# A decoder layer on one core: two raw attention outputs, constants shared by two stages, and empty expert rows written by copies from two other queues

## The chip, the cores and the metric

One core of a Trainium2 chip runs the whole program: a matrix engine (TensorE, PE in the rows), three compute engines (VectorE or DVE, ScalarE or ACT, GpSimd or POOL), SyncE (SP), which only issues transfers, and 16 DMA engines that all queues share. The metric is the device time of one execution in microseconds (us). Times within one execution are counted from the start of its span.

## The reference

A post-norm decoder layer in float32, 32 batches of 100 tokens of width 256, in three stages:

```python
x = layernorm(x + attn(x, WQ, WK, WV_down, WV_up))
x = layernorm(x + xattn(x, ctx, mask, q_w, q_b, kv_w, kv_b, proj_w, proj_b))   # 16 heads of 16, 361 context rows
x = layernorm(x + ffn(x, router_w, gate_w, up_w, down_w))
# ffn: each token goes to one of 8 experts (argmax of the router);
# expert e gives  down[e] @ (silu(gate[e] @ x) * (up[e] @ x)),  inner width 704
```

## The kernel before

Each stage is one block: five lists of instructions, one for each engine, in an order written out by hand, with semaphores between them. A block ends when every engine has drained; only then does the next block start on any engine.

`cross_attention` walks over the batches as a pipeline. In its position b TensorE works on the scores of batch b, the weighted sums of batches b-1 and b-2, and the projection of batch b-3. Each engine has a `position(b)` that lists its steps, and a step for a batch that does not exist is left out. For batch n, the sums over the values gather in one PSUM bank, `o_ps`; `raw_out` copies them with ScalarE to `o_raw`; SP carries the softmax sums in it to another layout (`sums_over`); VectorE inverts them (`invert`); SP takes the inverses to DRAM and back, spread over partitions (`inverses_away`, `inverses_back`); GpSimd multiplies (`scale`, semaphore `o_normed`); TensorE projects (`project`); VectorE adds the residual and normalizes; TensorE and VectorE route each token to an expert and find its row; GpSimd scatters the 100 token rows into the DRAM tensor `sorted` (`scatter`, semaphores `x2_out`), which has room for 3328 rows per expert. `tally` holds the next free row of each expert. On TensorE's list, `project(b - 3)` stands ahead of `attend(b - 2, 3)` in one position. At position 0 SP also fills an idle region at the end of `sorted` with empty rows (zeros, and a token number that is out of bounds). Weights of the experts' gate and up projections are loaded during this stage (`fetch`); only the last slice has to wait, since its place in SBUF holds small tensors of cross-attention, among them a matrix of ones.

SP's list ends with a wait for `x2_out`, so that all token rows have landed when the block ends.

`experts` first needs, for each expert, the number of its tiles of 128 rows. SP loads six constants, TensorE sums `tally` over the partitions with a matrix of ones (`counted`), VectorE makes the row numbers that follow each expert's last token (`fill_of`, one per partition) and then, in some twenty small steps, the table of tiles: the first row (`row_of`) and the expert (`expert_of`) of each of 32 tiles. A tile takes 128 rows, so an expert's last tile reaches past its tokens: GpSimd scatters 128 empty rows behind each expert's last token, one indirect DMA for each expert, from an SBUF tensor of zeros. SP waits for the table (`rows_ready`) and for the eight scatters (`filled`), then loads tiles (`load`: read the row number into a register, issue the DMA), two ahead of the tile in work. ScalarE issues the last gate/up slice, the down weights of experts 0 to 3, copies the first transposed tile to SBUF (`turned_tile(0, 0)`), and issues the down weights of experts 4 to 7.

TensorE transposes a tile (`turn`, L1256), multiplies it with the gate and up weights (`gate_up`, L1267), transposes the hidden tile (L1278) and multiplies with the down weights (`down`, L1290), which needs all down weights (`dn_in`).

Of the kernel before, what the change touches and what calls it, by code (L numbers as in the profile page):

```python
# [13 lines left out]
F32 = mybir.dt.float32  # L14
# [430 lines left out]
def cross_attention(nc, io, mem):  # L445
# [6 lines left out]
    with ExitStack() as ctx:  # L452
# [8 lines left out]
        ident = sb("b_ident", [128, 128])  # L461
# [4 lines left out]
        wp, v_bias = sb("b_wp", [128, 4, E]), sb("b_v_bias", [128, 4, D2 + 1])  # L466
# [16 lines left out]
        o_raw, inv, o_T = sb("b_o_raw", [128, 4 * S]), mem["inv_o"][:, 0, :], mem["inv_o"][:, 1, :]  # L483
# [14 lines left out]
        x2_out = [sem(f"b_x2_out{p}") for p in range(2)]  # L498
# [23 lines left out]
        def live(n):  # L522
# [3 lines left out]
        early = ((ident[:, :], io["ident"]), (q_raw, io["q_w"]), (q_bias_raw[:, :], io["q_b"]), (k_bias[:, :], io["k_b"]))  # L526
        late = ((wp[:, :, :], io["p_w"]), (earlier, io["earlier"]), (ones, io["ones"][:, 0:S]),
                (number[:, :], io["number"]), (tally[:, :], io["tally"]), (rank[:, :], io["rank"]), (router[:, :, :], io["router"]))
# [20 lines left out]
        def _(sp):  # L549
# [45 lines left out]
            def sums_over(n):  # L595

                if live(n):
                    sp.wait_ge(o_evac, n + 1)
                    wait(sp, inv_ready, n)
                    sp.dma_start(sums[:, :], o_raw[D2:128:32, :].rearrange("q (r c) -> q r c", r=16)).then_inc(sums_in, 16)  # L600
# [66 lines left out]
            for p in range(2):  # L667
                sp.wait_ge(x2_out[p], 16 * (B // 2))

        @block.gpsimd  # L670
        def _(pool):
            def context_lo(n):
                if live(n):
                    pool.wait_ge(c_hi_made, n + 1)
                    wait(pool, v_ready, 3 * (n - 1))
                    pool.tensor_tensor(c_lo[:, n % 2], c_T[:, :, :], raw(c_hi[:, n % 2]), ALU.subtract).then_inc(c_split, 1)  # L676

            def scale(n):
                if live(n):
                    pool.wait_ge(inv_in, 16 * n + 16)  # L680
                    wait(pool, y_ready, n)
                    pool.tensor_tensor(o_T, o_raw[:, :], inv, ALU.mult).then_inc(o_normed, 1)  # L682

            def scatter(n):
                if live(n):
                    pool.wait_ge(slot_steps, 4 * n + 3)
                    pool.indirect_dma_start(out=io["sorted"], out_offset=bass.IndirectOffsetOnAxis(ap=slot_of[:, n % 2:n % 2 + 1], axis=0),
                                            in_=y[:, n % 2, :], in_offset=None).then_inc(x2_out[n % 2], 16)

            def inverse_root(n):  # L690
                if live(n):
                    pool.wait_ge(var_ready, n + 1)
                    pool.tensor_tensor(rstd[:, :], veps[:, :], half[:, :], ALU.pow).then_inc(rstd_ready, 1)

# [198 lines left out]
        def _(act):  # L893
# [46 lines left out]
            def raw_out(n):  # L940
                if live(n):
                    act.wait_ge(attended, 4 * n + 4)
                    wait(act, o_normed, n)
                    act.activation(o_raw[:, :], o_ps[:, 0:4 * S], ACT.Copy).then_inc(o_evac, 1)
# [175 lines left out]
def experts(nc, io, mem):  # L1120
# [8 lines left out]
    with ExitStack() as ctx:  # L1129
# [6 lines left out]
        ident = sb("c_ident", [128, 128])  # L1136
        ones = sb("c_ones", [S, 128])
        full, tile_no = sb("c_full", [1, CT]), sb("c_tile_no", [1, NT])
        region, lane = sb("c_region", [128, X]), sb("c_lane", [128, 1])
# [8 lines left out]
        fill_f, fill_of = sb("c_fill_f", [128, X]), sb("c_fill_of", [128, X], U32)  # L1148
        zeros = sb("c_zeros", [128, E + 1])
# [11 lines left out]
        ones_in, consts_in, dn_in, half_set = (sem(n) for n in ("c_ones_in", "c_consts_in", "c_dn_in", "c_half_set"))  # L1161
        counted, math, fill_ready, experts_ready, rows_ready = (sem(n) for n in (
            "c_counted", "c_math", "c_fill_ready", "c_experts_ready", "c_rows_ready"))
        filled = sem("c_filled")
        tile_in, out_out = [sem(f"c_tile_in{q}") for q in range(4)], [sem(f"c_out_out{p}") for p in range(2)]
# [23 lines left out]
        @block.sync  # L1189
        def _(sp):  # L1190
            sp.dma_start(ones[:, :], io["ones"]).then_inc(ones_in, 16)
            for dst, src in ((lane[:, :], io["lane"]), (region[:, :], io["region"]),
                             (full[:, :], io["full"]), (tile_no[:, :], io["tile_no"]), (ident[:, :], io["ident"])):
                sp.dma_start(dst, src).then_inc(consts_in, 16)  # L1194

            def load(j, q):
                if live(j):
                    row = sp.value_load(row_of[0:1, bass.ds(j, 1)], min_val=0, max_val=(X * ROOM + IDLE * SLOTS) - SLOTS)  # L1198
                    wait(sp, added, j - 3)
                    sp.dma_start(x_tile[:, q, :], io["sorted"][bass.ds(row, SLOTS), :]).then_inc(tile_in[q], 16)  # L1200

            def position(j, q):
                load(j + 2, (q + 2) % 4)

            sp.wait_ge(rows_ready, 1)
            sp.wait_ge(filled, 16 * X)
            for j in range(2):
                load(j, j)
            run(sp, position)
            for p in range(2):  # L1210
                sp.wait_ge(out_out[p], 16 * (NT // 2))

        @block.gpsimd
        def _(pool):
# [4 lines left out]
            pool.memset(zeros[:, :], 0.0).then_inc(half_set, 1)  # L1219
            pool.wait_ge(half_set, 3)  # L1220
            pool.memset(zeros[:, E:E + 1], float(B * S)).then_inc(half_set, 1)
            pool.wait_ge(half_set, 4)
            pool.wait_ge(fill_ready, 1)

            for x in range(X):
                pool.indirect_dma_start(out=io["sorted"], out_offset=bass.IndirectOffsetOnAxis(ap=fill_of[:, x:x + 1], axis=0),  # L1226
                                        in_=zeros[:, :], in_offset=None).then_inc(filled, 16)

# [16 lines left out]
        def _(pe):  # L1245
            pe.wait_ge(ones_in, 16)
            pe.matmul(count_ps[:, 0:X], ones[:, :], tally[:, :], start=True, stop=True).then_inc(counted, 1)
# [4 lines left out]
            def turn(j, q):  # L1252
                pe.wait_ge(tile_in[q], 4 * (j - q + 4))
                wait(pe, xT_evac, j)
                for k in range(KE):
                    last = pe.transpose(xT_ps[:, SLOTS * k:SLOTS * k + SLOTS], x_tile[:, q, 128 * k:128 * k + 128], ident[:, :])  # L1256
# [15 lines left out]
            def turn_hidden(j, p):  # L1272
# [3 lines left out]
                for c in range(FC):  # L1276
                    n = min(128, FF - 128 * c)
                    last = pe.transpose(hT_ps[c // 4][0:n, SLOTS * (c % 4):SLOTS * (c % 4) + SLOTS],  # L1278
                                        hidden[:, p, 128 * c:128 * c + n], ident[:, :])
# [25 lines left out]
            pe.wait_ge(consts_in, 16 * 5)  # L1305
# [7 lines left out]
        def _(act):  # L1313
# [21 lines left out]
            act.wait_ge(consts_in, 16 * 5)  # L1335
            gu_last = gu[:, X - 1, KE - 1, :]
            act.dma_start(gu_last, io["gate_up"][(X * KE - 1) * 128:, :]).then_inc(gu_in, 16)
            for x in range(X):
# [6 lines left out]
        def _(dve):  # L1345
# [8 lines left out]
            def running_sum(buffers, n):  # L1354

                at, step = 0, 1
                while step < n:
# [6 lines left out]
            dve.wait_ge(consts_in, 16 * 5)  # L1364
            dve.wait_ge(counted, 1)
            then(dve.tensor_tensor(fill_f[:, :], count_ps[:, 0:X], lane[:, 0:1].to_broadcast([128, X]), ALU.add))
            dve.tensor_copy(fill_of[:, :], fill_f[:, :]).then_inc(fill_ready, 1)
            then(dve.tensor_tensor(count[:, :], count_ps[0:1, 0:X], region[0:1, :], ALU.subtract))

            then(dve.tensor_tensor(over[:, :, :], count[:, :].unsqueeze(2).to_broadcast([1, X, CT]),  # L1370
                                   full[:, :].unsqueeze(1).to_broadcast([1, X, CT]), ALU.is_gt))
# [6 lines left out]
                                   tile_no[:, :].unsqueeze(2).to_broadcast([1, NT, X]), ALU.is_le))  # L1378
# [3 lines left out]
            then(dve.scalar_tensor_tensor(out=row_f[:, :], in0=tile_no[:, :], scalar=float(SLOTS), in1=row_f[:, :],  # L1382
# [48 lines left out]
def decoder_layer(nc, io, phases="abc"):  # L1431


    with ExitStack() as ctx:
# [25 lines left out]
        tally = ctx.enter_context(nc.sbuf_tensor("tally", [S, X], F32))  # L1460
        gate_up_in = ctx.enter_context(nc.semaphore("gate_up_in"))
        gu_flat = gu[:, :, :, :].rearrange("p x k f -> p (x k f)")
        if "b" in phases:


            late = carve(gu_flat[:, (X * KE - 2) * 2 * FF:], {"k_w": (KE, E), "v_w": (KE, E), "zeros": (1, E + 1)})
            last = rows_of(carve(gu_flat[:, (X * KE - 1) * 2 * FF:], {
                "x1_T": (KE, S), "x2_T": (KE, S), "inv_o": (2, 4 * S), "earlier": (1, S), "ones": (1, S)}), {"earlier": S, "ones": S})
            cross_attention(nc, io, late | last | {"tally": tally, "gate_up": gu_flat, "gate_up_in": gate_up_in})
        if "c" in phases:  # L1470
            dn = ctx.enter_context(nc.sbuf_tensor("down", [128, X, FC, E], F32))
            experts(nc, io, {"gate_up": gu, "down": dn, "tally": tally, "gate_up_in": gate_up_in})
# [73 lines left out]
```

## Time and profile before

| | us |
|---|---|
| median of 3 runs (1509.57 to 1521.74) | 1517.09 |
| profiled execution | 1507.5 |
| its span | 1505.3 |
| cross-attention's block opens, first load | 454.60 |
| the experts' block opens, first load | 1204.88 |
| first gate/up matmul | 1229.52 |

The span is what the profiler recorded from the first instruction to the last; the execution's own time lies 2.2 us above it. The rows of the section below name an instruction by engine, line, operation and tiles (written on the left of the arrow, read on the right). `SPq` and `ACTq` are the issue of a DMA from a queue; the time to landing stands in the view of DMA issues.

### The profile page before, as it was taken

How to read it: one execution, taken by the hardware profiler on the slowest of the kernel's cores; microseconds unless marked ns; L12 is line 12 of the kernel's file. 1: busy time of each engine (PE TensorE's matmuls, PEld its weight loads, DVE VectorE, ACT ScalarE, POOL GpSimd, SP SyncE). 2: the span in 40 equal slices, each digit the busy share in tenths (PEclk: the TensorE clock that was granted, in tenths of full speed). 3: DMA queues.
4: the chain of work that ended last, by engine and by line, in shares of the span. 5: the costliest groups of instructions: out<-in, count | busy, mean ns of one | idle time of the engine just before them, and what ended most of it. 6: DMA issues, size and time to landing. Idle time of an engine off the chain costs nothing. (4 is left out here: it accounts for less than half of the span.)

```text
span 1505.3 us, 30075 instructions
## 1 busy us (share of the span) xinstructions
PE 1286.9 (85%) x9898; PEld 1101.2 (73%) x9899; DVE 933.9 (62%) x2329; ACT 728.7 (48%) x2291; POOL 413.2 (27%) x352
## 2 busy tenths in 40 slices
PE   6999999999962688888889888898888439999997
PEld 5899989999951576777778776777777327777775
DVE  6888998888855456666666666666665213443433
ACT  7888778878721154544555544554454112222221
POOL 2454444455432012211222122221221121212212
PEclk9999999999985699999998999999898669999999
DMA  3212221222213978777887777877773060100100
GB/s 148 50 36 65 63 66 34 66 66 50 49 48 106 229 204 197 186 188 190 202 199 170 198 204 189 207 187 190 187 175 72 20 232 24 34 26 30 31 28 13
DMA packets 159391, 175.39 MB, mean 117 GB/s; under 512 B 78143, under 2 KB 140870, under 8 KB 158759
## 3 DMA queue, kind: packets, MB, share of 16 engines
q1 hardware_dynamic: 154006, 159.22, 42.3%
q0 software_dynamic: 3968, 7.63, 1.5%
q10 hardware_dynamic: 1296, 7.01, 1.3%
q8 instruction: 65, 1.06, 0.3%
q14 instruction: 56, 0.45, 0.1%
HBM read 115.51 MB, written 58.61 MB: 116 GB/s over the span
## 5 line engine op out<-in xcount | busy, mean ns | idle before, releaser
L1061 DVE TENSOR_REDUCE b_neg_max<-b_bank 100x1 f32<-100x361 f32 x512 | 256.6, 525 | 126.4 <-PE b_bank L775 122.5
L901 ACT ACTIVATE b_probs<-b_bank 120x400 f32<-120x400 f32 (+1 forms) x384 | 190.2, 502 | 107.9 <-PE b_bank L786 105.6
L775 PE MATMUL b_bank<-b_k_stack,b_q_stack 97*100 97x362 f32 x512 | 193.5, 382 | 33.8 <-DMA b_q_stack<-queries 33.7
L285 ACT ACTIVATE a_probs<-a_scores,a_neg_max 100x100 f32<-100x100 f32 x512 | 185.6, 366 | 3.6 <-DVE a_share L377 1.9
L330 POOL TENSOR_TENSOR a_diag<-a_probs,a_ident 100x800 f32<-100x800 f32 x64 | 124.8, 1951 | 219.1 <-ACT a_probs L285 208.9
L1267 PE MATMUL c_bank<-gate_up,c_x_T 128*128 x512 | 159.2, 465 | 0.6 <-ACT c_x_T L1317 0.6
L786 PE MATMUL b_bank<-b_q_stack,b_k_stack 99*120 99x200 f32 (+1 forms) x768 | 147.3, 275 | 1.1 <-DMA b_q_stack<-b_max_lo 0.4
L786 PEld LDWEIGHTS b_bank<-b_q_stack,b_k_stack 99*120 99x120 f32 (+1 forms) x768 | 141.7, 195 | 4.8 <-DMA b_q_stack<-b_max_lo 2.0
L1267 PEld LDWEIGHTS c_bank<-gate_up,c_x_T 128*128 128x128 f32 x512 | 96.0, 193 | 49.7 <-issue 3.0
L775 PEld LDWEIGHTS b_bank<-b_k_stack,b_q_stack 97*100 97x100 f32 x512 | 89.9, 177 | 56.4 <-DMA b_q_stack<-queries 36.6
L676 POOL TENSOR_TENSOR b_c_lo<-b_c_T,b_c_hi 128x724 fp32r<-128x724 f32 x32 | 55.4, 1731 | 259.3 <-ACT b_c_hi L957 259.3
L916 ACT ACTIVATE b_k_parts<-b_bank,b_k_bias 128x362 fp32r<-128x362 f32 x64 | 36.1, 564 | 166.9 <-PE b_bank L750 166.9
L810 PE MATMUL b_bank<-b_wp,gate_up 128*100 128x256 f32 x256 | 74.6, 442 | 43.1 <-POOL gate_up L682 43.1
L800 PE MATMUL b_bank<-b_probs,b_v 120*17 120x100 f32 (+1 forms) x3072 | 94.9, 258 | 16.0 <-ACT b_probs L901 15.1
L232 PE MATMUL a_bank<-a_q_blk,a_kT 128*100 128x200 f32 x512 | 97.0, 332 | 0.7 <-DVE a_scores L362 0.7
L285 ACT ACTIVATION_READ_ACCUMULATOR a_probs<-a_scores,a_neg_max 100x1 f32 x512 | 96.9, 189 | 0.0
L1423 DVE TENSOR_TENSOR c_hidden<-c_gate,c_bank 128x352 f32<-128x352 f32 x64 | 33.4, 521 | 96.2 <-PE c_bank L1267 96.2
L810 PEld LDWEIGHTS b_bank<-b_wp,gate_up 128*100 128x100 f32 x256 | 45.6, 188 | 63.3 <-POOL gate_up L682 50.6
L1290 PE MATMUL c_bank<-down,c_h_T 128*128 x384 | 88.3, 379 | 1.5 <-DVE c_h_T L1415 1.5
L800 PEld LDWEIGHTS b_bank<-b_probs,b_v 120*17 120x17 f32 (+1 forms) x3072 | 65.0, 99 | 33.2 <-ACT b_probs L901 23.5
L232 PEld LDWEIGHTS a_bank<-a_q_blk,a_kT 128*100 128x100 f32 x512 | 84.8, 166 | 3.4 <-issue 1.4
L273 ACT ACTIVATE a_q_blk<-a_bank 64x400 f32<-64x400 f32 x128 | 63.7, 498 | 33.9 <-PE a_bank L213 28.3
(180 smaller groups left out, 2873.9 us busy)
## 6 DMA issues: line engine op xcount, KB each, us to landing
b_k_stack<-keys SPq DMA_DIRECT2D x64, 543.0 KB, 6.0
keys<-b_k_parts SPq DMA_DIRECT2D x64, 362.0 KB, 2.8
a_shareT<-shares SPq DMA_DIRECT2D x128, 100.0 KB, 3.0
b_c_T<-in_ctxT SPq DMA_DIRECT2D x32, 362.0 KB, 6.1
keys<-b_k_parts SPq DMA_DIRECT2D x64, 181.0 KB, 3.6
gate_up<-in_gate_up SPq DMA_DIRECT2D x15, 704.0 KB, 7.6
queries<-b_q_parts SPq DMA_DIRECT2D x32, 300.0 KB, 3.8
b_q_stack<-queries SPq DMA_DIRECT2D x64, 150.0 KB, 5.9
```

The costliest lines, as they stand in the source:

```text
L232: last = pe.matmul(score_ps[i][0:S, 2 * S * (b % 2):2 * S * (b % 2) + 2 * S], kT[:, c % 2, S * b:S * b + S], q_blk[:, c % 2, b].rearrange( ...
L273: last = act.activation(q_blk[rows, c % 2, :, h, :], q_ps[rows, 0:GS].rearrange("p (b s) -> p b s", b=GB), ACT.Copy, scale=D1 ** -0.5)
L285: last = act.activation(probs[:, c % 2, i, b, :], scores[:, c % 2, i, b, :], ACT.Exp, bias=neg_max[:, c % 2, i, b:b + 1], accum_out=total[ ...
L330: pool.tensor_tensor(diag[:, c % 2].rearrange("s i b t -> s (i b) t"), probs[:, c % 2].rearrange("s i b t -> s (i b) t"), eye, ALU.mult).t ...
L775: pe.matmul(bank_of("rows", n, t)[0:S, 0:SC], q_stack[0:MASK_ROW + 1, n % 3, t // 2, t % 2, :], k_stack[0:MASK_ROW + 1, n % 3, t // 2, :], ...
L786: last = pe.matmul(exp_ps[e % 2][0:w, 2 * S * i:2 * S * i + 2 * S], k_stack[:, n % 3, 2 * r + i, c0:c0 + w], q_stack[:, n % 3, 2 * r + i, ...
L800: last = pe.matmul(o_ps[32 * q:32 * q + D2 + 1, S * quad:S * quad + S], v[0:w, n % 2, j, 4 * quad + q, :], probs[0:w, j, quad % 2, S * q:S ...
L810: last = pe.matmul(misc_ps[0:S, 0:E], o_T[:, S * quad:S * quad + S], wp[:, quad, :], start=(quad == 0), stop=(quad == 3))
L901: act.activation(probs[0:w, j, r % 2, :], exp_ps[e % 2][0:w, 0:4 * S], ACT.Exp).then_inc(exp_done, 1)
L1061: dve.tensor_reduce(neg_max[:, n % 2, t:t + 1], bank_of("rows", n, t)[0:S, 0:S2], AX_X, ALU.max, negate=True).then_inc(max_done, 1)
L1267: last = pe.matmul(ps[h][:, 0:QF], x_T[:, p, k, :], gu[:, bass.ds(x, 1), k, cols].rearrange("p a f -> p (a f)"), start=(k == 0), stop=(k = ...
L1290: last = pe.matmul(y_ps[:, 0:E], h_T[:, c, :], dn[:, bass.ds(x, 1), c, :].rearrange("p a e -> p (a e)"), start=(c == 0), stop=(c == FC - 1))
```

## The change

- Cross-attention has two `o_raw` tensors, used in turn, so `raw_out(n)` waits for the scaling of batch n-2 instead of n-1.
- The identity, and the three constants on expert regions and tile numbers (now in one tensor `limits`, on one partition), are shared by both blocks and loaded in cross-attention; three more loads stand in SP's `late` list. The matrix of ones is cross-attention's, with 100 columns instead of 128. `v_bias` moves into the space of the second last gate/up slice. The experts' block loads none of these.
- The wait for `x2_out` moves from the end of cross-attention to SP's list in the experts' block, ahead of the first tile load.
- The row numbers are one per expert, on one partition, without the add of a lane number. GpSimd's tensor of zeros and its eight scatters go. SP (experts 0, 2, 4, 6) and ScalarE (1, 3, 5, 7) each read a row number into a register and copy 128 empty rows from the idle region of `sorted` to that row, both ends in DRAM. On ScalarE this stands between the last gate/up slice and the down weights; on SP ahead of the wait for the tile table.

```diff
-        o_raw, inv, o_T = sb("b_o_raw", [128, 4 * S]), ...
+        o_raw, inv, o_T = sb("b_o_raw", [128, 2, 4 * S]), ...
...
-                (number[:, :], io["number"]), (tally[:, :], io["tally"]), (rank[:, :], io["rank"]), (router[:, :, :], io["router"]))
+                (number[:, :], io["number"]), (tally[:, :], io["tally"]), (rank[:, :], io["rank"]), (mem["limits"][:, 0:X], io["region"][0:1, :]), (mem["limits"][:, X:X + CT], io["full"]), (mem["limits"][:, X + CT:], io["tile_no"]), (router[:, :, :], io["router"]))
...
             sp.wait_ge(zeros_out, 16)
-            for p in range(2):
-                sp.wait_ge(x2_out[p], 16 * (B // 2))
...
             def raw_out(n):
                 if live(n):
                     act.wait_ge(attended, 4 * n + 4)
-                    wait(act, o_normed, n)
-                    act.activation(o_raw[:, :], o_ps[:, 0:4 * S], ACT.Copy).then_inc(o_evac, 1)
+                    wait(act, o_normed, n - 1)
+                    act.activation(o_raw[:, n % 2, :], o_ps[:, 0:4 * S], ACT.Copy).then_inc(o_evac, 1)
...
+        def fill(eng, experts):
+            eng.wait_ge(fill_ready, 1)
+            for x in experts:
+                row = eng.value_load(fill_of[0:1, x:x + 1], min_val=0, max_val=X * ROOM - SLOTS)
+                eng.dma_start(io["sorted"][bass.ds(row, SLOTS), :], io["sorted"][X * ROOM:X * ROOM + SLOTS, :]).then_inc(filled, 16)
...
         def _(sp):
-            sp.dma_start(ones[:, :], io["ones"]).then_inc(ones_in, 16)
-            for dst, src in ((lane[:, :], io["lane"]), (region[:, :], io["region"]),
-                             (full[:, :], io["full"]), (tile_no[:, :], io["tile_no"]), (ident[:, :], io["ident"])):
-                sp.dma_start(dst, src).then_inc(consts_in, 16)
...
+            fill(sp, range(0, X, 2))
             sp.wait_ge(rows_ready, 1)
             sp.wait_ge(filled, 16 * X)
+            for p in range(2):
+                sp.wait_ge(mem["x2_out"][p], 16 * (B // 2))
...
-            pool.wait_ge(fill_ready, 1)
-            for x in range(X):
-                pool.indirect_dma_start(out=io["sorted"], out_offset=bass.IndirectOffsetOnAxis(ap=fill_of[:, x:x + 1], axis=0),
-                                        in_=zeros[:, :], in_offset=None).then_inc(filled, 16)
...
-            pe.wait_ge(ones_in, 16)
-            pe.matmul(count_ps[:, 0:X], ones[:, :], tally[:, :], start=True, stop=True).then_inc(counted, 1)
+            pe.matmul(count_ps[0:S, 0:X], ones, tally[:, :], start=True, stop=True).then_inc(counted, 1)
...
-            act.wait_ge(consts_in, 16 * 5)
+            act.wait_ge(counted, 1)
             gu_last = gu[:, X - 1, KE - 1, :]
             act.dma_start(gu_last, io["gate_up"][(X * KE - 1) * 128:, :]).then_inc(gu_in, 16)
+            fill(act, range(1, X, 2))
...
-            dve.wait_ge(consts_in, 16 * 5)
             dve.wait_ge(counted, 1)
-            then(dve.tensor_tensor(fill_f[:, :], count_ps[:, 0:X], lane[:, 0:1].to_broadcast([128, X]), ALU.add))
-            dve.tensor_copy(fill_of[:, :], fill_f[:, :]).then_inc(fill_ready, 1)
+            dve.tensor_copy(fill_of[:, :], count_ps[0:1, 0:X]).then_inc(fill_ready, 1)
```

## Rows read from the trace of the kernel before

**Rows 1.** The page's first line.

```profile
span 1505.3 us, 30075 instructions
```

**Rows 2.** Chain that ended last, longest pieces: start, us, what; hand-over and first tile.

```profile
1206.76 1.73 DMA c_ident<-in_ident
...
1218.67 6.36 DMA sorted<-c_zeros,c_fill_of
...
1226.10 2.06 DMA c_x_tile<-sorted
1228.30 0.68 PE c_bank L1256 x2
1229.52 7.28 PE c_bank L1267 x16
...
1243.57 2.59 PE c_bank L1290 x12
```

**Rows 3.** Timeline of all engines over the hand-over: start, us, engine, line, operation.

```profile
1200.47 1.06 POOL L687 DMA_INDIRECT sorted<-b_y,b_slot_of  x1 [4.96 <-DVE tally L1053]
1204.88 0.32 SPq L1191 DMA_DIRECT2D c_ones<-in_ones  x1
...
1206.68 0.59 PE L1247 MATMUL c_bank<-tally,c_ones 100*128 100x8 f32 x2 [7.13 <-DMA c_ones<-in_ones]
...
1208.51 0.39 ACTq L1337 DMA_DIRECT2D gate_up<-in_gate_up  x1
...
1208.71 0.17 DVE L1367 CAST c_fill_of<-c_fill_f 128x8 uint32<-128x8 f32 x1
...
1209.70 0.99 POOL L1226 DMA_INDIRECT sorted<-c_zeros,c_fill_of  x1 [3.93 <-DVE c_fill_of L1367]
...
1213.08 0.17 DVE L1384 CAST c_row_of<-c_row_f 1x32 int32<-1x32 f32 x1
...
1226.10 3.71 SPq L1200 DMA_DIRECT2D c_x_tile<-sorted  x4
```

**Rows 4.** Cross-attention's block end (L452): operation, ns min/median/max, start.

```profile
L452 POOLq DRAIN  x1: 4449/4449/4449, 1200.2 to 1200.2; - x1
...
L452 SPq DRAIN  x1: 13/13/13, 1203.5 to 1203.5; - x1
```

**Rows 5.** DMA issues, us to landing: tile loads from 1226.1 and 1229.4, last scatter.

```profile
c_x_tile<-sorted SPq DMA_DIRECT2D x1, 128.5 KB, 2.1
...
c_x_tile<-sorted SPq DMA_DIRECT2D x1, 128.5 KB, 6.3
...
sorted<-b_y,b_slot_of POOLq DMA_INDIRECT x1, 2.8
```

**Rows 6.** Stretches of 2 us: engines' busy us, then PEclk, DMA share, GB/s.

```profile
1212.00:1214.00 2.00, 0.00 (x0) 0.00 (x0) 1.64 (x6) 0.00 (x0) 1.41 (x2) 0.50 1.03 387
...
1226.00:1228.00 2.00, 0.00 (x0) 0.00 (x0) 0.00 (x0) 0.00 (x0) 0.00 (x0) 0.50 0.27 66
...
1234.00:1236.00 2.00, 2.00 (x7) 1.26 (x7) 0.52 (x1) 0.35 (x1) 0.00 (x0) 0.97 1.03 422
...
1240.00:1242.00 2.00, 2.00 (x8) 1.27 (x7) 0.52 (x1) 0.30 (x1) 0.00 (x0) 1.00 0.00 0
```

**Rows 7.** Timeline of TensorE and ScalarE, last batch of cross-attention.

```profile
1174.13 3.74 PE L810 MATMUL b_bank<-b_wp,gate_up 128*100 128x256 f32 x8 [1.33 <-POOL gate_up L682]
1177.80 1.20 PE L800 MATMUL b_bank<-b_probs,b_v 121*17 121x100 f32 x24
...
1179.07 0.50 ACT L944 ACTIVATE b_o_raw<-b_bank 128x400 f32<-128x400 f32 x1 [5.73 <-PE b_bank L800]
```

**Rows 8.** Timeline of SP, VectorE and TensorE, start of cross-attention.

```profile
460.28 0.34 SPq L654 DMA_DIRECT2D tally<-in_tally  x1
...
475.59 4.06 DVE L1110 MEMSET b_q_stack<- 3x4800 f32 x1 [0.95 <-issue]
...
480.86 2.00 PE L735 MATMUL b_bank<-gate_up,b_wq 128*128 128x100 f32 x8 [10.31 <-DVE b_k_parts L1005]
```

More of the change, by code:

```diff
@@ L459, in cross_attention @@
         front_ps, stream_ps, exp_ps, o_ps, misc_ps = bank[0], bank[1:4], bank[4:6], bank[6], bank[7]
-        ident = sb("b_ident", [128, 128])
+        ident = mem["ident"]
         q_bias, k_bias, q_bias_raw = sb("b_q_bias", [PR, 2]), sb("b_k_bias", [PR, 2]), sb("b_q_bias_raw", [PR, 2])
@@ L465, in cross_attention @@
         wv_hi, wv_lo = (sb(f"b_wv_{n}", [128, KE, E], F32R) for n in ("hi", "lo"))
-        wp, v_bias = sb("b_wp", [128, 4, E]), sb("b_v_bias", [128, 4, D2 + 1])
+        wp, v_bias = sb("b_wp", [128, 4, E]), mem["v_bias"]
         sums, inv_sums = sb("b_sums", [64, 4 * 4 * S // 64]), sb("b_inv_sums", [64, 4 * 4 * S // 64])
@@ L482, in cross_attention @@
         mask_f = probs[0:B, 0, 0, 0:SC]
-        o_raw, inv, o_T = sb("b_o_raw", [128, 4 * S]), mem["inv_o"][:, 0, :], mem["inv_o"][:, 1, :]
+        o_raw, inv, o_T = sb("b_o_raw", [128, 2, 4 * S]), mem["inv_o"][:, 0, :], mem["inv_o"][:, 1, :]
         q_raw = mem["inv_o"].rearrange("p a s -> p (a s)")[:, 0:KE * E].rearrange("p (k e) -> p k e", k=KE)
@@ L497, in cross_attention @@
         x1_in = [sem(f"b_x1_in{i}") for i in range(6)]
-        x2_out = [sem(f"b_x2_out{p}") for p in range(2)]
+        x2_out = mem["x2_out"]
         mask_in, q_in, max_in = ([sem(f"b_{n}{s}") for s in range(3)] for n in ("mask_in", "q_in", "max_in"))
@@ L524, in live @@
             return 0 <= n < B
-        early = ((ident[:, :], io["ident"]), (q_raw, io["q_w"]), (q_bias_raw[:, :], io["q_b"]), (k_bias[:, :], io["k_b"]))
+        early = ((ident, io["ident"]), (q_raw, io["q_w"]), (q_bias_raw[:, :], io["q_b"]), (k_bias[:, :], io["k_b"]))
         late = ((wp[:, :, :], io["p_w"]), (earlier, io["earlier"]), (ones, io["ones"][:, 0:S]),
-                (number[:, :], io["number"]), (tally[:, :], io["tally"]), (rank[:, :], io["rank"]), (router[:, :, :], io["router"]))
+                (number[:, :], io["number"]), (tally[:, :], io["tally"]), (rank[:, :], io["rank"]), (mem["limits"][:, 0:X], io["region"][0:1, :]), (mem["limits"][:, X:X + CT], io["full"]), (mem["limits"][:, X + CT:], io["tile_no"]), (router[:, :, :], io["router"]))
         passes = lambda hi_a, lo_a, hi_b, lo_b: ((hi_a, hi_b), (lo_a, hi_b), (hi_a, lo_b))
@@ L599, in sums_over @@
                     wait(sp, inv_ready, n)
-                    sp.dma_start(sums[:, :], o_raw[D2:128:32, :].rearrange("q (r c) -> q r c", r=16)).then_inc(sums_in, 16)
+                    sp.dma_start(sums[:, :], o_raw[D2:128:32, n % 2, :].rearrange("q (r c) -> q r c", r=16)).then_inc(sums_in, 16)
             def inverses_away(n):
@@ L681, in scale @@
                     wait(pool, y_ready, n)
-                    pool.tensor_tensor(o_T, o_raw[:, :], inv, ALU.mult).then_inc(o_normed, 1)
+                    pool.tensor_tensor(o_T, o_raw[:, n % 2, :], inv, ALU.mult).then_inc(o_normed, 1)
             def scatter(n):
@@ L1134, in experts @@
         count_ps = bank[0]
[L1136 to L1139, printed above, removed]
+        ident, ones = mem["ident"], mem["ones"]
+        region, full, tile_no = (mem["limits"][:, a:a + n] for a, n in ((0, X), (X, CT), (X + CT, NT)))
         count = sb("c_count", [1, X])
@@ L1147, in experts @@
         row_f, row_of = sb("c_row_f", [1, NT]), sb("c_row_of", [1, NT], I32)
-        fill_f, fill_of = sb("c_fill_f", [128, X]), sb("c_fill_of", [128, X], U32)
-        zeros = sb("c_zeros", [128, E + 1])
+        fill_of = sb("c_fill_of", [1, X], I32)
         x_tile = sb("c_x_tile", [SLOTS, 4, E + 1])
@@ L1159, in experts @@
         pause = sb("c_pause", [1, 1])
-        ones_in, consts_in, dn_in, half_set = (sem(n) for n in ("c_ones_in", "c_consts_in", "c_dn_in", "c_half_set"))
+        dn_in, half_set = sem("c_dn_in"), sem("c_half_set")
         counted, math, fill_ready, experts_ready, rows_ready = (sem(n) for n in (
@@ L1218, in _ @@
             pool.wait_ge(half_set, 2)
[L1219 to L1222, printed above, removed]
-            pool.wait_ge(fill_ready, 1)
-            for x in range(X):
-                pool.indirect_dma_start(out=io["sorted"], out_offset=bass.IndirectOffsetOnAxis(ap=fill_of[:, x:x + 1], axis=0),
-                                        in_=zeros[:, :], in_offset=None).then_inc(filled, 16)
             def position(j, q):
@@ L1255, in turn @@
                 for k in range(KE):
-                    last = pe.transpose(xT_ps[:, SLOTS * k:SLOTS * k + SLOTS], x_tile[:, q, 128 * k:128 * k + 128], ident[:, :])
+                    last = pe.transpose(xT_ps[:, SLOTS * k:SLOTS * k + SLOTS], x_tile[:, q, 128 * k:128 * k + 128], ident)
                 last.then_inc(xT_ready, 1)
@@ L1278, in turn_hidden @@
                     last = pe.transpose(hT_ps[c // 4][0:n, SLOTS * (c % 4):SLOTS * (c % 4) + SLOTS],
-                                        hidden[:, p, 128 * c:128 * c + n], ident[:, :])
+                                        hidden[:, p, 128 * c:128 * c + n], ident)
                 last.then_inc(hT_ready, 1)
@@ L1303, in position @@
                     down(j - 1, 1 - p)
-            pe.wait_ge(consts_in, 16 * 5)
             turn(0, 0)
@@ L1362, in running_sum @@
                 return at
-            dve.wait_ge(consts_in, 16 * 5)
             dve.wait_ge(counted, 1)
-            then(dve.tensor_tensor(fill_f[:, :], count_ps[:, 0:X], lane[:, 0:1].to_broadcast([128, X]), ALU.add))
-            dve.tensor_copy(fill_of[:, :], fill_f[:, :]).then_inc(fill_ready, 1)
-            then(dve.tensor_tensor(count[:, :], count_ps[0:1, 0:X], region[0:1, :], ALU.subtract))
+            dve.tensor_copy(fill_of[:, :], count_ps[0:1, 0:X]).then_inc(fill_ready, 1)
+            then(dve.tensor_tensor(count[:, :], count_ps[0:1, 0:X], region, ALU.subtract))
             then(dve.tensor_tensor(over[:, :, :], count[:, :].unsqueeze(2).to_broadcast([1, X, CT]),
-                                   full[:, :].unsqueeze(1).to_broadcast([1, X, CT]), ALU.is_gt))
+                                   full.unsqueeze(1).to_broadcast([1, X, CT]), ALU.is_gt))
             then(dve.tensor_reduce(tiles_of[:, :], over[:, :, :], AX_X, ALU.add))
@@ L1377, in _ @@
             then(dve.tensor_tensor(passed[:, :, :], ends[:, e, :].unsqueeze(1).to_broadcast([1, NT, X]),
-                                   tile_no[:, :].unsqueeze(2).to_broadcast([1, NT, X]), ALU.is_le))
+                                   tile_no.unsqueeze(2).to_broadcast([1, NT, X]), ALU.is_le))
             then(dve.tensor_scalar(step[:, :], tiles_of[:, :], -float(SLOTS), float(ROOM), ALU.mult, ALU.add))
@@ L1381, in _ @@
             then(dve.tensor_reduce(row_f[:, :], jump[:, :, :], AX_X, ALU.add))
-            then(dve.scalar_tensor_tensor(out=row_f[:, :], in0=tile_no[:, :], scalar=float(SLOTS), in1=row_f[:, :],
+            then(dve.scalar_tensor_tensor(out=row_f[:, :], in0=tile_no, scalar=float(SLOTS), in1=row_f[:, :],
                                           op0=ALU.mult, op1=ALU.add))
@@ L1460, in decoder_layer @@
         tally = ctx.enter_context(nc.sbuf_tensor("tally", [S, X], F32))
+        ident = ctx.enter_context(nc.sbuf_tensor("ident", [128, 128], F32))
+        limits = ctx.enter_context(nc.sbuf_tensor("limits", [1, X + CT + NT], F32))
         gate_up_in = ctx.enter_context(nc.semaphore("gate_up_in"))
+        x2_out = [ctx.enter_context(nc.semaphore(f"x2_out{p}")) for p in range(2)]
+        shared = {"tally": tally, "ident": ident[0:128, :], "limits": limits[:, :], "gate_up_in": gate_up_in, "x2_out": x2_out}
         gu_flat = gu[:, :, :, :].rearrange("p x k f -> p (x k f)")
         if "b" in phases:
-            late = carve(gu_flat[:, (X * KE - 2) * 2 * FF:], {"k_w": (KE, E), "v_w": (KE, E), "zeros": (1, E + 1)})
+            late = carve(gu_flat[:, (X * KE - 2) * 2 * FF:], {"k_w": (KE, E), "v_w": (KE, E), "zeros": (1, E + 1), "v_bias": (4, D2 + 1)})
             last = rows_of(carve(gu_flat[:, (X * KE - 1) * 2 * FF:], {
                 "x1_T": (KE, S), "x2_T": (KE, S), "inv_o": (2, 4 * S), "earlier": (1, S), "ones": (1, S)}), {"earlier": S, "ones": S})
-            cross_attention(nc, io, late | last | {"tally": tally, "gate_up": gu_flat, "gate_up_in": gate_up_in})
+            cross_attention(nc, io, late | last | shared | {"gate_up": gu_flat})
         if "c" in phases:
             dn = ctx.enter_context(nc.sbuf_tensor("down", [128, X, FC, E], F32))
-            experts(nc, io, {"gate_up": gu, "down": dn, "tally": tally, "gate_up_in": gate_up_in})
+            experts(nc, io, shared | {"gate_up": gu, "down": dn, "ones": last["ones"][:, 0, :]})
 def _constants(np):
```

## The prediction, made before the change was run

> **What bounds the kernel now.** The page gives the profiled execution's span, 1505.3 us, against a time of 1507.5, so 2.2 us lie around the span [rows 1]. The three runs shown have a median of 1517.09 (1509.57 to 1521.74), 9.6 above the profiled one. Differences are worked out in the profiled execution and taken off the median at the end.
>
> I read the chain that ended last next, because the change touches only the hand-over from cross-attention to the experts [rows 2]. The reader should see that from 1229.5 the chain is TensorE alone, tile after tile, to the end: whatever moves the first gate/up matmul (L1267, 1229.52) moves the end by as much, as long as nothing later becomes late. Ahead of it the chain is one line of hand-offs without slack: the identity's load (lands 1208.49), the row numbers, eight scatters of empty rows on GpSimd, the last of them issued at 1218.67 and landed at 1225.03, the first token tile's load (1226.10 to 1228.16), its transpose at 1228.30. So 24.6 us pass between the block's first instructions (1204.88) and L1267.
>
> Third, the engines' timeline over the hand-over gives each hand-off's duration [rows 3]. Fourth, what the closing of the cross-attention block waited for [rows 4]. Fifth, issue-to-landing times with and without other traffic [rows 5]. Sixth, clock and DMA rate in short stretches [rows 6].
>
> **Two raw outputs: nothing.** The old wait in `raw_out(n)` asks for the scaling of batch n-1. But TensorE's list has `project(n-1)`, which waits for that same scaling, ahead of `attend(n, 3)`, and `raw_out(n)` waits for `attend(n, 3)` anyway. The trace shows the order for the last batch: projection 1174.13, attention 1177.80, copy 1179.07, released by TensorE [rows 7]. The dropped wait was always satisfied. If TensorE's order were not there, the cover would be gone and the gain at most the idle time before that copy, 5.73 us in one batch.
>
> **Semaphore x2_out moved out of the block's end: nothing.** SP got past it and drained at 1203.5. GpSimd's drain began at 1200.2, lasted 4.449 us and ended at 1204.65; everything starts at 1204.8 [rows 4]. GpSimd's drain follows its own last scatter (1200.47, 1.06 long) [rows 3], which the change keeps. So the new block also opens at 1204.88. If I am wrong and SP was the holder, at most 1204.65 - 1201.53 = 3.1 us are to be had. In its new place the wait is for something that landed at 1203.3: free.
>
> **Constants loaded earlier: 3.2 us on the path, none at the other end.** Three short loads join SP's early list, ahead of the four `v_bias` loads and the mask's store. Each costs what its neighbours do, 0.34 us and 0.04 between them, so 1.15 us [rows 8]. Behind them wait the fold matmul (L888) and the first keys. Both are covered: VectorE fills buffers until 479.65 (L1110), and TensorE's next step, L735 at 480.86, waits for VectorE. Without that cover the cost is 1.15 us. `v_bias` and the identity only change address. In the expert block, six loads go. The counting matmul starts at once, 1204.9 instead of 1206.68, lasts 0.59 [rows 3], and ends at 1205.5. VectorE no longer waits for the identity, and the row numbers are one cast (0.17) instead of an add and a cast: ready at 1205.7, where it was 1208.88.
>
> **Empty rows by SP and ScalarE: most of the gain.** GpSimd's eight scatters were 1.28 us apart, 10 us for all. Now each queue reads a row number into a register and issues a DRAM-to-DRAM copy of 128.5 KB, four times. The trace has that pair of steps in SP's tile loads: 1.07 us from the releasing semaphore (1225.03) to the DMA instruction (1226.10) [rows 2], and four loads in 3.71 us, of which the last instruction is about 0.34, so 1.12 apart [rows 3]. SP: 1205.75 + 1.07 + 3 x 1.12 = 1210.2. ScalarE first issues the last gate/up slice (0.39, from 1205.55), then 1205.94 + 1.07 + 3 x 1.12 = 1210.4. A register read on ScalarE is not in the trace; I take SP's price and, as the upper bound, twice it (4.4 more). VectorE's tile table is ready at 1205.7 + 4.4 = 1210.1, the 4.4 being 1208.88 to 1213.25 [rows 3], so SP does not wait for it.
>
> How long such a copy takes to land no row shows. From below, the tile load of the same bytes: 2.1 [rows 5]. From above, the last scatter while the down weights streamed: 6.36 [rows 2]. I take 2.8, the scatter of 100 token rows into the same tensor on idle DMA engines [rows 5], because at 1210 only the 0.7 MB gate/up slice is ahead, and the rate in full stream, 387 GB/s [rows 6], moves that and the eight copies (1.77 MB) in 4.6 us, about the time over which they are issued. All landed: 1210.4 + 2.8 = 1213.2.
>
> **Where the stall goes: the first tile's load.** In the old order the four first down-weight loads were through before the tile was fetched (the scatters beside them had landed, 1225.03), and the load took 2.06. Now ScalarE issues those 3.15 MB right behind its copies, at about 1210.9, and they stream for 8.1 us at 387 GB/s, until 1220 or so. SP issues the tile's load at 1213.2 + 1.07 = 1214.3, in the middle of that. The trace has this case: the one tile load issued while down weights streamed took 6.3 us, the others 2.0 to 2.1 [rows 5]. I take 6.3: landed at 1220.6. The Trainium skill's page DMA: Bandwidth & Descriptors (section Anatomy of one DMA) fits one DMA as about 2.0 us plus bytes over 436 GB/s; by it the load would be an estimated 2.3 us and the time about 4 us lower, as in the first rival; the idle loads (2.06) agree with it and the load beside the weights does not.
>
> From landing to L1267 0.14 + 1.22 us stay as they were [rows 2]: 1220.6 + 1.36 = 1222.0.
>
> The second half of the down weights is issued after the tile's transpose, as before, so it keeps its distance to the first down matmul: before, DMA was empty at 1240 and L1290 began at 1243.57 [rows 2, 6]; at least 3.5 us to spare. The gate/up slice is issued 3 us earlier. Neither ends last.
>
> **Sum.** 1229.5 - 1222.0 = 7.5 us: 3.2 from the constants, 8.5 from the copies' issue and landing beyond that (the last landing moves from 1225.0 to 1213.2, 11.8 in all), and 4.2 given back by the tile load. The profiled execution would be 1500.0; the median 1517.1 - 7.5 = 1509.6.
>
> **Rivals.**
>
> 1. *The tile load is not slowed.* Its 128 rows slip between the down weights' and take 2.06, and the copies land in 2.1. Gain 7.5 + 4.2 + 0.7 = 12.4 us, 1504.7. For it: most tile loads take 2.1. Against it: the one under the same traffic took 6.3.
>
> 2. *The hand-over is slower than its prices.* Copies land like the old scatters (6.36): gain 7.5 - 3.6 = 3.9, 1513.2. ScalarE's register reads cost double: gain 3.1, 1514.0. Or the clock: it was 0.50 at 1226 to 1228 and 0.97 from 1234 to 1236 [rows 6], some 4.5 us after TensorE began steady work; should it rise at the old time and not with the work, 7.5 us more at half speed cost 3.8, gain 3.7. Two of them together leave nothing: 1517. For it: a register read on ScalarE and a DRAM-to-DRAM copy are both unseen.
>
> 3. *Slower: the copies do not spread over the DMA engines.* Full rate is 387 GB/s over 16 engines, 24 GB/s for one. A copy carried by one engine takes 131.6 KB / 24 = 5.4 us, eight in line 43.5, from 1206.8 to about 1252 with the usual landing; then 1.07 + 2.06 + 1.36, so L1267 at 1256, 27 us later than now: 1544. It decides from the point where the last copy lands 7.5 us later than I say, at 1220.7; at 1236 it is slower by 1%. For it: no DMA here has DRAM on both sides. Against it: the tile load reads the same tensor's rows with the engines' mean share at 0.27 over 2 us [rows 6], where a single engine could give 0.06.
>
> Beside rival 3 stands a rule of the Trainium skill, DMA: Bandwidth & Descriptors, section Why a DMA increments its semaphore by 16 and not by 1: the number of engines is the largest divisor up to 16 of the outer dimension, 16 for 128 rows, which speaks against it; no run here shows it for DRAM on both sides.
>
> **How the numbers follow.** Forecast (gain 4 to 10): 0.62. Rival 1: 0.19. Rival 2: 0.14. Rival 3: 0.05. The predicted time is 1509.6. The bounds of the unknown costs reach from 1504.7 to 1517; the runs of before lie up to 7.5 below and 4.7 above their median, so the low end goes a further 5.7 down to 1499 and the high end stays at 1517.5; rival 3 and the far tails are left out. About 1% (15.2 us) is what a measurement of this kernel can tell from no change. No sum reaches a gain of 15.2; scatter can carry rival 1 there four times in ten and the forecast one in ten: faster 0.14. Slower: 0.05, rival 3. Same: 0.81.
>
> **What would show it.** In the changed profile: block start still held by GpSimd's drain of some 4.4 us (else the x2_out step is wrong); the cast of row numbers 0.8 us after the counting matmul begins; the fourth copy issued some 5.5 us after the block opens on both queues; copies landing in 2 to 4 us; the tile load landing in 4 to 6.5 us beside the down weights (2 means rival 1); the first L1267 about 17 us after the block opens instead of 24.6; the tiles after it as far apart as before. Copies on few DMA engines, or a wait for down weights ahead of the first L1290, would make the prediction wrong.

## The result, and the profile after

The changed kernel takes 1510.55 us in the median of 20 runs (1501.18 to 1519.15), the kernel before 1517.08 in 20 runs of its own. The recorded ratio is 0.9965, 95% interval 0.9948 to 0.9982: 5.3 us less, with 2.7 to 7.9 inside the interval (the bare medians lie 6.5 apart). The forecast was 7.5 us less and 1509.6.

One profiled execution does not show this in its span, which is longer than before (1509.2 against 1505.3 [rows 1]). Cross-attention alone lasted 757.1 us in it, from its first load (456.46) to the opening of the experts' block (1213.55), where it lasted 750.3 before, and it differs by more among kernels below whose cross-attention is the changed one, or the changed one with two more small loads: from 748.7 us (e6) to 761.2 (e7, the changed kernel again). So the hand-over is compared from the block's opening, the first GpSimd memset or SP load. From there to the end of the span 295.65 us pass instead of 300.42, 4.8 less, which agrees with the 5.3.

The chain that ended last, changed kernel, answers to [rows 2] (start, us, what):

```profile
1219.62 5.21 DMA sorted<-sorted
1225.62 6.66 DMA c_x_tile<-sorted
1233.58 7.79 PE c_bank L1256 x16
```

The scatters of empty rows and the identity's load are gone from it. A copy and the tile's load stand in their place, and both are long. The timeline of all engines, answering to [rows 3]:

```profile
1209.09 1.06 POOL L685 DMA_INDIRECT sorted<-b_y,b_slot_of  x1 [4.96 <-DVE tally L1051]
1213.55 0.10 POOL L1215 MEMSET c_half<- 128x1 f32 x1 [3.41 <-POOLq L452]
1213.59 0.47 PE L1236 MATMUL c_bank<-tally,gate_up 100*100 100x8 f32 x2 [5.41 <-PEq L452]
...
1214.10 0.15 DVE L1354 CAST c_fill_of<-c_bank 1x8 int32<-1x8 f32 x1 [5.26 <-PE c_bank L1236]
...
1215.30 4.64 SPq L1166 DMA_DIRECT2D sorted<-sorted  x4
...
1220.19 3.12 ACTq L1330 DMA_DIRECT2D down<-in_down  x4
1225.62 3.74 SPq L1197 DMA_DIRECT2D c_x_tile<-sorted  x4
```

Row numbers are ready 0.7 us after the opening (4.0 before), the last copy is issued 6.07 us after it (the last scatter 13.8 before). The first gate/up matmul starts at 20.03 us instead of 24.64: 4.6 us sooner.

The block's end, answering to [rows 4], shows SP there 20 us before the opening (1213.55) and GpSimd's drain as long as ever:

```profile
L452 SPq DRAIN  x1: 300/300/300, 1193.4 to 1193.4; - x1
...
L452 POOLq DRAIN  x1: 4502/4502/4502, 1208.8 to 1208.8; - x1
```

The DMA issues in flight at 1219.7 to 1220.1, that is the last copy of each queue (KB, us to landing), answering to [rows 5]:

```profile
sorted<-sorted SPq DMA_DIRECT2D x1, 128.5 KB, 3.3
sorted<-sorted ACTq DMA_DIRECT2D x1, 128.5 KB, 5.2
```

The start of cross-attention, answering to [rows 8]:

```profile
477.64 4.06 DVE L1108 MEMSET b_q_stack<- 3x4800 f32 x1 [0.95 <-issue]
...
482.92 2.00 PE L733 MATMUL b_bank<-gate_up,b_wq 128*128 128x100 f32 x8 [10.57 <-DVE b_k_parts L1003]
```

From the first load (456.46, 454.60 before) to this matmul pass 26.46 us, 26.26 before. The three added loads are covered.

### The profile page after: what moved, and what is told of

Its sections match the earlier page's. It is cut to its first block and busy times, and to the rows that moved or that the text cites. A ratio compares the mean times of both kernels' runs of the same rounds, so it can differ in the third digit from the quotient of the medians.

```text
span 1509.2 us, 30108 instructions
## 1 busy us (share of the span) xinstructions
PE 1290.3 (85%) x9898; PEld 1104.7 (73%) x9899; DVE 935.8 (62%) x2328; ACT 728.8 (48%) x2291; POOL 405.0 (27%) x342
## 5 line engine op out<-in xcount | busy, mean ns | idle before, releaser
L1225 POOL TENSOR_TENSOR c_rstd<-c_veps,c_half 128x1 f32<-128x1 f32 x32 | 18.1, 565 | 231.8 <-DVE c_veps L1390 231.8
```

## The experiments

Theory A is that of the prediction, with one addition that the trace after suggests: the last copies land late because ScalarE issues the down weights right behind them. Theory B: a copy with DRAM on both sides is slow in itself. A further rival is that another part of the change carries the gain. Each ratio is against the kernel before on the same chip; chips differ (its medians are 1517.08, 1509.77 and 1513.57). Times of the hand-over, in us from the block's opening:

| kernel | last landing | tile load, us | first gate/up | first down | end of span |
|---|---|---|---|---|---|
| before | 20.2 | 2.06 | 24.64 | 38.53 | 300.4 |
| changed | 11.3 | 6.66 | 20.03 | 34.42 | 295.7 |
| changed again (e7) | 10.2 | 7.08 | 19.38 | 33.71 | 295.0 |
| e1, two parts undone | 10.3 | 6.75 | 19.11 | 32.47 | 293.7 |
| e2, constants alone | 16.7 | 2.13 | 21.21 | 34.25 | 296.5 |
| e3, copies from SBUF | 12.4 | 6.28 | 20.72 | 34.78 | 296.0 |
| e4, weights after the tile | 9.1 | 2.03 | 14.70 | 31.36 | 292.7 |
| e5, weights around the tile | 9.9 | 2.09 | 14.03 | 30.53 | 291.9 |
| e6, scatters, weights after | 13.5 | 2.05 | 19.47 | 35.95 | 299.6 |

The last two columns also hold what the clock gives or takes: see the last section. From the first down matmul to the end of the last one 253.6 to 253.7 us pass in every kernel but e6 (255.4), so nothing between the two becomes late.

**e1: two parts undone.**

```diff
             sp.wait_ge(zeros_out, 16)
+            for p in range(2):
+                sp.wait_ge(x2_out[p], 16 * (B // 2))
...
-            for p in range(2):
-                sp.wait_ge(mem["x2_out"][p], 16 * (B // 2))
...
-                    wait(act, o_normed, n - 1)
+                    wait(act, o_normed, n)
```

> The changed kernel with two of its parts undone: one raw output with its old wait, and the wait for x2_out back at the end of cross-attention. My theory: both are worth nothing, since TensorE's order and GpSimd's own drain hold these places. The experts' block opens 4.4 to 4.5 us after the start of the last token scatter, as in both kernels (4.41 before, 4.46 after), and the first gate/up matmul starts 20.0 us after the block opens, within 0.5. Rival, that the moved wait or the second raw output carries the measured gain: the block opens more than 1 us later after the last scatter, and the time goes back to that of before.

Measured: ratio 0.9977 (0.9947 to 1.0006), which overlaps the changed kernel's and decides nothing by itself. The timeline does:

```profile
1208.32 1.06 POOL L687 DMA_INDIRECT sorted<-b_y,b_slot_of  x1 [4.96 <-DVE tally L1053]
1212.74 0.10 POOL L1215 MEMSET c_half<- 128x1 f32 x1 [3.37 <-POOLq L452]
...
1231.85 6.75 PE L1256 MATMUL c_bank<-gate_up,c_x_T 128*128 x16 [0.56 <-ACT c_x_T L1305]
```

The block opens 4.42 us after the last scatter starts (4.41 before, 4.46 changed), and the first gate/up follows at 19.11, 0.4 us sooner than the range I gave and not later. As to the raw outputs, the only engine that ScalarE's 32 copies sat idle for is TensorE, with one output (6.1 us in all, two copies) as with two (6.6, two copies in the changed kernel); the scaling on GpSimd, which the second output was to take out of the way, released none of them. The two parts are worth nothing that a trace can show.

**e2: the constants alone.**

```diff
+            then(dve.tensor_tensor(fill_f[:, :], count_ps[:, 0:X], mem["lane"].to_broadcast([128, X]), ALU.add))
+            dve.tensor_copy(fill_of[:, :], fill_f[:, :]).then_inc(fill_ready, 1)
...
-            fill(sp, range(0, X, 2))
...
-            fill(act, range(1, X, 2))
...
+            for x in range(X):
+                pool.indirect_dma_start(out=io["sorted"], out_offset=bass.IndirectOffsetOnAxis(ap=fill_of[:, x:x + 1], axis=0),
+                                        in_=zeros[:, :], in_offset=None).then_inc(filled, 16)
```

> The changed kernel with the empty rows scattered by GpSimd as before (row numbers on 128 partitions; a lane number and a matrix of ones with 128 columns are loaded with the other constants in cross-attention). My theory: the constants alone are worth 3.0 us of the 4.6 that the two traces show: first gate/up matmul 21.6 us after the block opens (24.6 before), row numbers ready 0.9 us after it opens, scatters 1.28 us apart, the last landing in 6 to 7 us. Rival, that the hand-over is held by the transfers and not by when it starts: 24 us or more, because the scatters and the down weights stream at the same rate whatever the start.

Measured: ratio 0.9971 (0.9939 to 1.0003). The chain:

```profile
1218.23 5.91 DMA sorted<-c_zeros,c_fill_of
1225.22 2.13 DMA c_x_tile<-sorted
1228.65 6.44 PE c_bank L1265 x16
```

First gate/up at 21.21, 3.4 us sooner than before and close to the 21.6 expected. So at the first gate/up matmul 3.4 of the change's 4.6 to 5.5 us (its two profiles and e1) are the constants', and the new queues, with eight copies issued twice as fast, bring only 1.2 to 2.1. At the first down matmul even that cannot be told from nothing: e2 stands at 34.25, the changed kernel at 34.42 and 33.71 (e1 at 32.47), because the clock rose 2.6 us sooner behind the first gate/up in e2 than in the changed kernel (last section). e2 has one profile.

**e3: copies from SBUF.**

```diff
-                eng.dma_start(io["sorted"][bass.ds(row, SLOTS), :], io["sorted"][X * ROOM:X * ROOM + SLOTS, :]).then_inc(filled, 16)
+                eng.dma_start(io["sorted"][bass.ds(row, SLOTS), :], zeros[:, :]).then_inc(filled, 16)
```

> The changed kernel with the eight copies reading the empty rows from SBUF, as GpSimd's scatters did, instead of from DRAM; queues and order as they are. Theory A, the copies land late because the down weights are issued right behind ScalarE's: no difference, the last copy of ScalarE lands in 4.5 us or more, the first gate/up matmul 20 us after the block opens. Theory B, DRAM on both sides is slow in itself: all copies land in 2.1 to 2.8 us instead of 3.0 to 5.2, the first gate/up matmul 17.5 to 18.5 us after the block opens.

Measured: ratio 0.999 (0.996 to 1.0019). Issue is shorter (0.33 to 0.39 us an instruction, 0.53 to 0.67 with DRAM on both sides), and the landings are later, not earlier:

```profile
1216.00 6.54 DMA sorted<-c_zeros
1223.31 6.28 DMA c_x_tile<-sorted
```

Theory B falls. In these landings of 3.5 to 6.5 us a source in SBUF is worse; why is left open.

**e4: down weights after the first tile.**

```diff
             fill(act, range(1, X, 2))
+            act.wait_ge(tile_in[0], 16)
             for x in range(X):
```

> The changed kernel, but ScalarE waits for the first token tile to land before it issues the down weights of experts 0 to 3 (4 to 7 follow, as they do, the tile's transpose). Theory A, the down weights delay the last copies and the first tile: the last copy lands in 3.4 us or less, the tile load in 2.1, so the first gate/up matmul starts 13.6 to 14.2 us after the block opens, 6 us sooner. All 6.3 MB of down weights then take 16 us at 387 GB/s from 12 us on, so the first down matmul, 14 us behind the first gate/up, waits 1 to 3 us for them; the rest of the 6 us, 3 to 5, is kept. Theory B, copies slow in themselves: the last copy still takes 5 us, first gate/up matmul at 15.5 us. If neither the copies nor the tile care for the down weights: 20 us, no change.

Measured: ratio 0.9967 (0.9936 to 0.9997). Chain, then timeline:

```profile
1213.97 3.04 DMA sorted<-sorted
1217.81 2.03 DMA c_x_tile<-sorted
```

```profile
1222.61 7.21 PE L1256 MATMUL c_bank<-gate_up,c_x_T 128*128 x16 [2.04 <-ACT c_x_T L1305]
...
1239.27 2.85 PE L1279 MATMUL c_bank<-down,c_h_T 128*128 x12 [2.65 <-DMA down<-in_down]
```

With the weights out of the way the last copy lands in 3.04 us and the tile in 2.03: theory A on both. The start at 14.70 misses 13.6 to 14.2 because ScalarE was still issuing weights when the transpose was done (a wait of 2.04 instead of 0.56; without it 13.2), and the first down matmul now waits 2.65 us for weights, as expected. The collision costs 4.4 to 5.3 us of the first gate/up's time; 1.1 to 3.1 of that is still there at the first down matmul. The time alone does not tell e4 from the changed kernel (0.9967 against 0.9965 and 0.9963); the trace does.

**e6: scatters, weights after.** The `act.wait_ge` of e4 added to e2.

> The constants alone (GpSimd scatters the empty rows) with ScalarE held until the first tile has landed before it issues down weights. If the down weights are what makes scatters land late, the last one lands in about 2.8 us instead of 5.9, the first gate/up matmul starts at 18 us after the block opens (21.2 with the weights in front), and the queues' share of the change, without the collision, is 18 - 14.7 = 3.3 us. If scatters of 128 rows are slow in themselves: landing 5.5 us or more, first gate/up at 20.5 us or later.

The one execution of it took 1506.3 us, which decides nothing by itself. Its chain:

```profile
1214.99 2.72 DMA sorted<-c_zeros,c_fill_of
1218.79 2.05 DMA c_x_tile<-sorted
```

The scatter too lands in 2.72 instead of 5.91. First gate/up at 19.47, later than the 18 expected because ScalarE held it up by 2.1, as in e4. With the collision gone on both sides, the new queues are worth 19.47 - 14.70 = 4.8 us at that matmul (one profile each, on two chips), two to four times what the change got of them.

Behind it the hold does not pay for the scatters: the first down matmul waits for weights and comes 1.7 us later than in e2.

```profile
1240.16 4.14 PE L1288 MATMUL c_bank<-down,c_h_T 128*128 x12 [2.62 <-DMA down<-in_down]
```

These twelve matmuls took 4.14 us, 2.75 in e2; the granted clock fell from 1.00 to 0.50 while they ran (0.50 from 1242 to 1244) and was back at 1.00 from 1245. In e4 it stayed at 1.00 after a wait as long.

**e5: weights around the tile.**

```diff
+            act.dma_start(dn[:, 0], io["down"][0]).then_inc(dn_in, 16)
             fill(act, range(1, X, 2))
-            for x in range(X):
-                if x == X // 2:
+            act.wait_ge(tile_in[0], 16)
+            for x in range(1, X):
+                if x == 2:
                     turned_tile(0, 0)
```

> The changed kernel with the down weights of expert 0 issued ahead of ScalarE's copies, those of expert 1 when the first tile has landed, then the copy of the transposed tile, then experts 2 to 7. In the kernel that held all down weights back, the first gate/up matmul began 14.7 us after the block opened, 2.0 of it a wait for ScalarE, which was issuing weights, and the first down matmul waited 2.65 us for weights. If both waits come from where the issues stand: first gate/up at 13.2 to 13.8 us, the first down matmul without a wait of more than 1 us, at 27.0 to 28.5 us after the block opens (31.4 there), so 3 to 4 us less than that kernel. Rival: the early weights push the last copies back by the 2 us that their 0.79 MB take at 387 GB/s, last copy landed 11 us after the block opens instead of 9.1, first gate/up at 15.5: nothing gained.

Measured: 1501.49 us, ratio 0.9934 (0.9905 to 0.9964), the lowest of all; the changed kernel on the same chip has 0.9963. The intervals overlap, so the order between the two rests on the trace:

```profile
1225.85 7.58 PE L1256 MATMUL c_bank<-gate_up,c_x_T 128*128 x16 [0.56 <-ACT c_x_T L1305]
...
1242.35 2.85 PE L1279 MATMUL c_bank<-down,c_h_T 128*128 x12 [2.14 <-DMA down<-in_down]
```

ScalarE's wait is gone (0.56). The start at 14.03 is 0.2 later than hoped, since the copies landed at 9.9 instead of 9.1. The wait for down weights went only from 2.65 to 2.14, and the first down matmul starts at 30.53, not at 27 to 28.5: the seven loads (5.5 MB) took 17.6 us from the first issue (1224.58) to the last landing (1242.2), where the full rate (387 GB/s [rows 6]) would make it 14.2. My expectation had counted neither the time before the first bytes nor the tile loads beside them; how much of the 3.4 us each makes was not separated. Against the changed kernel's two profiles this is 3.2 to 3.9 us sooner, against the kernel before 8.0.

**e7: the changed kernel again.**

> The changed kernel itself, on the chip of the two above, to set the size of its gain beside them and to see how much the hand-over of one kernel differs between two profiles. First gate/up matmul 19 to 20 us and first down matmul 32.5 to 34.5 us after the block opens; time 4 to 7 us below the kernel before.

Measured: 1507.0 us, ratio 0.9963 (0.9934 to 0.9991), which is 5.6 us of the kernel before's 1513.57. Its chain repeats the long copy and the longer load:

```profile
1222.09 4.15 DMA sorted<-sorted
1227.02 7.08 DMA c_x_tile<-sorted
1235.40 7.73 PE c_bank L1256 x16
```

## Why the prediction came out as it did

The sign, the place and most of the size were right: 7.5 us forecast, 5.3 measured; in the compared traces 4.6 at the first gate/up matmul and 4.1 at the first down matmul. 7.5 lies inside the interval of the time, so it is the traces that show a miss. Step by step, against the 17.1 us from opening to first gate/up that the forecast's sum gives and the 20.03 measured:

- *Two raw outputs and the moved wait, nothing*: held, by e1; GpSimd's drain kept the block's end at 4.4 to 4.5 us after its last scatter in every profile.
- *Early loads hidden*: held, 26.46 against 26.26 us.
- *Constants, 3.2 us*: held; row numbers ready at 0.70 instead of 0.82; in e2 the last scatter is issued 3.0 us sooner than before (10.79 against 13.79) and the first gate/up starts 3.4 sooner.
- *Copies issued from both queues by 5.52 us after the opening*: 6.07. Pairs of register read and DMA stood 1.4 us apart on average, not 1.12; ScalarE's first gap was 1.70, the next two 1.23. The issue instruction alone takes 0.53 to 0.67 with both ends in DRAM, where the tile loads' took 0.34. 0.55 us late.
- *Copies land in 2.8 us*: **this is the step that failed.** The last one took 5.21 (4.22 and 4.15 in e1 and e7). I asked only what was ahead of the copies; what came right behind the last of them on ScalarE's queue were the down weights. e4, which only holds those back, has 3.04. 2.4 us late, most of the miss in this trace (1.4 in e1 and e7).
- *Tile load beside the weights, 6.3 us*: held, 6.66 (7.08 and 6.75), against 2.03 in e4. The Trainium skill's page DMA: Bandwidth & Descriptors, section Anatomy of one DMA, fits a DMA issued from GpSimd as about 2.0 us plus bytes over 436 GB/s, for these bytes an estimated 2.3 us; e4's load comes near it, though from SP's queue, and the changed kernel's does not. The same page of the Trainium skill, section Issuing engines are not separate DMA queues, says that transfers issued from several engines interleave on the same 16 DMA engines; 2.03 against 6.66 agrees.
- *Load issued 1.07 us after the last landing*: 0.79. The first register read on a queue takes 0.49 us, a later one 0.27, and the tile's is no longer SP's first.
- *From landing to first gate/up 1.36 us*: 1.30.

Late by 0.55 + 2.41 + 0.36, early by 0.28 + 0.06: together 3.0 us, the difference between 17.05 (the same steps unrounded) and 20.03. The 0.12 by which the row numbers were early is inside the 0.55.

Of the rivals, the first (a load not slowed) is excluded for this kernel; e4 shows it would take another order. The second is what the miss belongs to: late copies were one of its three prices, set at 6.36. Its doubled register reads are excluded: the read takes 0.28 us on ScalarE and 0.29 on SP in the median. Its price for the clock, 3.8, does not show: the rise followed the work, 5.6 us behind the first gate/up (4.6 before), and did not keep its old time; what that 1.0 us more cost is 0.5, 14.39 us from first gate/up to first down against 13.89 before. The third (copies on few engines) is excluded by landings of 2.7 to 4.0 us in e4 for all eight copies, where its price was 5.4 for one.

One term the sum did not have: GpSimd's drain at the kernel's end is 0.7 us shorter without its eight scatters (last section), so that 4.1 us at the first down matmul become 4.8 at the end of the span.

## What to carry to other kernels

When a chain of short transfers is sped up, look at what the faster engine issues next on the same queue: here the bulk load that used to stream while the chain waited now streams through the chain's last two transfers, and took back more than half of what the faster issue was worth (1.2 to 2.1 us kept of 4.8 at the first gate/up matmul). Holding the bulk load until the short transfer has landed gives that back, until the bulk load itself is late: in e4 some of the gain was lost to that wait, and in e6, where the short transfers were slow, more than the hold gave. In e5 one piece went ahead and the copy of the first transposed tile was issued before most of the rest, 0.8 us better than e4 at the first down matmul; the two were not tried apart. A wait is worth removing only if it is the last one to be met: the list of drains at a block's end shows which engine that is.

## What was not expected of the hardware

GpSimd's drain at the block's end outlasts the landing of its own scatter: before, SP saw the scatter landed at 1203.3 and the drain ended at 1204.65 [rows 4]. In nine profiles it lasted 4.43 to 4.50 us.

The same drain at the kernel's end differs with what GpSimd did in the last block. With the eight scatters of empty rows in it (before, e2, e6) it takes 4.95 us, without them (the other six profiles) 4.28. The kernel before, then the changed one:

```profile
L1129 POOLq DRAIN  x1: 4948/4948/4948, 1500.1 to 1500.1; - x1
```

```profile
L1127 POOLq DRAIN  x1: 4275/4275/4275, 1504.7 to 1504.7; - x1
```

Why is left open.

TensorE's granted clock did not rise at a fixed distance from the start of its work. Where the first gate/up matmul started at 1228.65, in e2, the clock rose within the stretch that ends 3.0 us later; in the changed kernel (1233.58) it rose 5.6 us later. The rows are stretches of half a microsecond, first of e2, then of the changed kernel; the granted clock is the third number from the right, 0.50 in the stretch before each and 1.00 after it (1.2 and 2.4 GHz):

```profile
1231.15:1231.65 0.50, 0.50 (x2) 0.34 (x1) 0.00 (x0) 0.50 (x1) 0.00 (x0) 0.59 1.14 418
```

```profile
1239.08:1239.58 0.50, 0.50 (x3) 0.39 (x2) 0.19 (x1) 0.00 (x0) 0.00 (x0) 0.87 0.99 418
```

Every microsecond of it at half the clock costs about half a microsecond: a rise 2.6 us later goes with 1.35 us more from first gate/up to first down (14.39 in the changed kernel, 13.04 in e2; 13.36 in e1). So this moves the first down matmul by up to 1.4 us between profiles of nearly the same hand-over. The cause was not looked into. It also means that gains of one microsecond in this place are below what one profile can tell.
